# Padding the routing operands of a mixture-of-experts layer from 33 to 128 rows

## The chip, the cores and the metric

One Trainium2 chip, all 8 cores, each with 2 of the 16 sequences of 128 tokens; the cores don't talk to each other. The time is device microseconds of the slowest core, as the median over runs. TensorE does matmuls (PE; its weight loads are PEld), VectorE is DVE, ScalarE is ACT, GpSimd is POOL, SyncE is SP, which issues all loads.

## The reference, cut to what matters

Two decoder layers, each attention, a gated long convolution and a layer of experts, every part added to the running `x`. The part that the change touches is the first layer's experts (E = 16 experts of 176 hidden rows, top 6, and one shared expert of 352 rows):

```python
probs = softmax(xf @ gate_w.T)
_, idx = top_k(probs + gate_b, TOP_K)
cw = einsum('tk,tke->te', take_along_axis(probs, idx), one_hot(idx, E))
# for each expert e
h = silu(xf @ W1.T + B1) * (xf @ W3.T + B3)
y = y + cw[:, e] * (h @ W2.T + B2)
# the shared expert has weight 1
z = silu(xf @ ws1.T + bs1) * (xf @ ws3.T + bs3) @ ws2.T + bs2
```

## The kernel before

Each core holds its T = 256 tokens for the whole program, and five engines run five instruction streams written out by hand, tied together by semaphores; an engine never passes an instruction that waits. The stages come in this order: attention 0, convolution 0, experts 0, attention 1, convolution 1, experts 1. Products need near-float32 accuracy, so each operand is split into a high and a low part (ACT copies the high part, L120; DVE or POOL subtracts it for the low part, L124) and each product is three matmuls (L108 to L110).

**Experts 0.** The 16 experts and the shared one are laid end to end and cut into 13 slots of 256 hidden rows; a slot is two units of 128 rows (the last unit has 96), 25 units numbered 0 to 24. What follows is named by unit:

- hidden(n): 12 matmuls on PE, two sums of 128 x 256 tokens, gate and up (`hidden_sums`).
- spread(n): one matmul on PE, L1186 (`unit_weights`). It gives every hidden row the routing weight of its expert: the stationary operand is `picked`, a one-hot table whose rows are the 33 cells (16 for the high parts of the weights, 16 for the low, one that is always 1 for the shared expert), and the moving operand is `cellT`, the 33 cells by 256 tokens. Both have 33 rows.
- ACT applies silu (L1256), DVE multiplies gate and up with their biases (L1357) and then by the spread weight (L1370, "weigh"), ACT copies the high part (L120), POOL makes the low part (L124, `f_h_l`).
- out(n): 6 matmuls on PE that add the unit to two output sums (`output_sums`). It waits for the low part of unit n. Ahead of out(0) stand four matmuls with 33 rows (L1210) that add the output biases: `cellT` by `b2_h` and by `b2_l`.

From unit 2 on PE's stream is hidden(n+3), spread(n+2), out(n), over and over. Beside it run the weights of the slots to come: SP loads slot s+4, ACT splits slot s+3 (`in_h`, which waits until out of slot s-1 is done, as it takes that slot's buffer; `out_h`), and the low parts are shared: half of `in_l` and all of `out_l` on DVE, the other half of `in_l` on POOL. In between go pieces of later stages: 10 additions into the taps on DVE (L407, behind units 2 to 11) and products on POOL (L414, one a slot in slots 0 to 7).

**The table's way there.** In convolution 0 SP loads slot 2, then six small operands (L1082; the last and largest is `pick_raw`, the table), then slot 3. ACT waits for all six, splits them (`split_hi`), and only then copies `c_g`, which POOL needs for the skip term added to `x` (L1010, L1012), which DVE waits for ahead of the next norm; behind `c_g` ACT splits the weights of slots 1 and 2 and then keeps results of PE (L434, L449).

**The cells.** DVE makes the routing weights and writes them into `cell` (tokens by 33; L1340 to L1342), PE turns it with two transposes (L1231), ACT copies it to `cellT`.

Of the kernel before, what the change touches and what calls it, by code (L numbers as in the profile page):

```python
# [22 lines left out]
P = 128  # L23
# [95 lines left out]
def copy_hi(act, dst, src):  # L119
    return act.activation(dst, src, ACT.Copy)  # L120
# [6 lines left out]
class Core:  # L127


    def __init__(self, nc, stack, dram):  # L130
# [5 lines left out]
        self.ident = self.sbuf(stack, "ident_sb", [P, P])  # L136
        self.minus_half = self.sbuf(stack, "minus_half", [P, B])
        self.stats = self.sbuf(stack, "stats", [P, B, 6])
        self.mv = self.sbuf(stack, "mv", [P, B, 2])
# [914 lines left out]
class ExpertConstants:  # L1054


    def __init__(self, core, ctx):
        self.core = core
        cells = Layer0.cells
        self.picked = core.sbuf(ctx, "picked", [cells, Layer0.slots, HIDDEN], F32R)  # L1060
        self.bias = core.sbuf(ctx, "bias", [P, Layer0.slots, 2, NC])
        self.b2_raw = core.sbuf(ctx, "b2_raw", [cells, D])
        self.b2_h = core.sbuf(ctx, "b2_h", [cells, D], F32R)
        self.b2_l = core.sbuf(ctx, "b2_l", [cells, D], F32R)
        self.gate_b = core.sbuf(ctx, "gate_b", [P, Layer0.experts])
        layers = (Layer0, Layer1)
        self.r_raw = [core.sbuf(ctx, f"r_raw{k}", [P, DC, cfg.experts]) for k, cfg in enumerate(layers)]

        self.r_both = [core.sbuf(ctx, f"r_both{k}", [P, DC, 2 * cfg.experts], F32R) for k, cfg in enumerate(layers)]
        self.loaded, self.hi_done, self.lo_done = core.sems("consts_", "loaded hi_done lo_done")  # L1070

    def add_scratch(self, ctx):
        self.pick_raw = self.core.sbuf(ctx, "pick_raw", [Layer0.cells, Layer0.slots, HIDDEN])

# [35 lines left out]
def experts(core, ctx, ring, consts, sig, ahead, cfg):  # L1110
# [21 lines left out]
    if cfg.biased:  # L1132
        m = core.sbuf(ctx, tag + "m", [P, 2, T])
        c_h = core.sbuf(ctx, tag + "c_h", table, F32R)
        cell = core.sbuf(ctx, tag + "cell", [P, B, cfg.cells])
        cellT = core.sbuf(ctx, tag + "cellT", [cfg.cells, T], F32R)

# [20 lines left out]
    def tensor(pe, fill):  # L1158
# [69 lines left out]
        if cfg.biased:  # L1228
            pe.wait_ge(sig.cell_done, 1)
            for b in range(B):  # L1230
                last = pe.transpose(ps_cells[0:cfg.cells, b * S:(b + 1) * S], cell[:, b, :], ident[:, :])  # L1231
            last.then_inc(sig.turned, 1)
# [13 lines left out]
    def scalar(act, keep):  # L1246
# [24 lines left out]
        if cfg.biased:  # L1271
            act.wait_ge(sig.turned, 1)
            copy_hi(act, cellT[:, :], ps_cells[0:cfg.cells, 0:T]).then_inc(sig.cellT_done, 1)
        for i, unit in enumerate(units):
# [30 lines left out]
    def vector(dve):  # L1305
# [17 lines left out]
        def route():  # L1323
# [4 lines left out]
            if cfg.biased:  # L1328
# [9 lines left out]
                dve.tensor_tensor(c_h[:, :, :], prob[:, :, :], chosen[:, :, :], ALU.mult)  # L1338
                settle(dve.tensor_tensor(prob[:, :, :], prob[:, :, :], chosen[:, :, :], ALU.mult))
                dve.tensor_copy(cell[:, :, 0:E], c_h[:, :, :].bitcast(F32))  # L1340
                dve.memset(cell[:, :, 2 * E:cfg.cells], 1.0)
                dve.tensor_tensor(cell[:, :, E:2 * E], prob[:, :, :], c_h[:, :, :].bitcast(F32),  # L1342
# [312 lines left out]
def build(nc, dram, out):  # L1655
    with ExitStack() as stack:
# [19 lines left out]
        with nc.Block() as block:  # L1676
# [42 lines left out]
            @block.gpsimd  # L1719
            def _(pool):  # L1720
                a0.gpsimd(pool)
                c0.gpsimd(pool)
# [15 lines left out]
def pick(cfg):  # L1738

    table = np.zeros((cfg.cells, cfg.slots, HIDDEN), np.float32)  # L1740
    for s in range(cfg.slots):
# [49 lines left out]
def lay_out(inputs):  # L1791
# [28 lines left out]
    out["L0_b13"] = np.moveaxis(b13, 1, 0)  # L1820
    out["L0_b2"] = np.concatenate([a["L0_ffn_b2"], a["L0_ffn_b2"], a["L0_ffn_bs2"][None]])
    out["L0_routerT"] = a["L0_ffn_gate_w"].T
# [24 lines left out]
```

## Time and profile before

| | us |
|---|---|
| time, median of 3 runs | 247.87 (247.51 to 250.84) |
| profiled execution, first to last instruction, slowest core (core 5) | 245.5 |
| the other seven cores in it | 240.5 to 243.4 |
| what lies around the span, if that execution took the median | 2.4 |
| busy on core 5: PE / DVE / POOL / ACT | 217.9 / 177.0 / 151.0 / 127.7 |
| experts 0 on core 5, from the transposed cells to the last output | about 108.3 to 171.0 |

The profiled execution's own time is not listed apart from the three runs, so the table sets its span beside their median. A row of the timeline gives the start from the span's start, the length, the engine, the line and operation, output and inputs, the shape (for a matmul rows*columns of the stationary operand, then the moving one), and in brackets how long the engine had been idle and who ended that. Matmuls are pipelined, so their lengths overlap; what one costs PE in a stream is the distance from start to start. A row of the windows gives the stretch, its length, and the busy time of PE, PEld, DVE, ACT and POOL with the number of instructions, then the granted clock (1.00 is 2.4 GHz, 0.50 is 1.2 GHz), the share of the DMA engines and GB/s.

### The profile page before, as it was taken

Reading aid. Unit: us, or ns where it says so; the run is one execution under the profiler, and the core shown is the slowest. Engines: PE = TensorE matmul, PEld = TensorE weight load, DVE = VectorE, ACT = ScalarE, POOL = GpSimd, SP = SyncE. Lnnn points to the kernel's source line nnn. Section 1 sums busy time; section 2 is a strip of 40 time slices with the busy share of each in tenths; the row PEclk is TensorE's granted clock in tenths of the full one; section 3 lists DMA queues with packets and bytes.
Section 4 is the critical chain, followed back from the end, with each engine's and each line's share of the span. In section 5 each row is a group of like instructions: output and inputs, shape, how many; then the busy total and the mean of one; then the engine's idle time right before and its main releaser. Section 6 shows DMA issues by size and latency. Waiting matters only on the chain.

```text
span 245.5 us, 4478 instructions; the slowest of 8 cores (240.5 to 245.5 us)
## 1 busy us (share of the span) xinstructions
PE 217.9 (89%) x1513; PEld 194.7 (79%) x1513; DVE 177.0 (72%) x371; ACT 127.7 (52%) x303; POOL 151.0 (61%) x159
## 2 busy tenths in 40 slices
PE   1589999998959998879999999999977777999994
PEld 1479789998957987778899899898655766999994
DVE  1477876764696698576899976877396896657854
ACT  2444878566732382436665456665741223947631
POOL 1267797783964974938677776564144637366851
PEclk9959999999997999999999999999997999999999
DMA  5983897707604900070655445554003000343001
GB/s 112 228 272 57 241 392 208 240 0 235 250 0 103 241 3 0 11 250 0 199 137 179 131 128 140 192 167 151 0 0 128 3 0 0 131 128 128 3 0 44
DMA packets 16125, 29.65 MB, mean 121 GB/s; under 512 B 2342, under 2 KB 9287, under 8 KB 15815
## 3 DMA queue, kind: packets, MB, share of 16 engines
q1 hardware_dynamic: 16104, 29.38, 39.0%
q8 instruction: 12, 0.20, 0.3%
q14 instruction: 9, 0.07, 0.1%
HBM read 29.11 MB, written 0.26 MB: 120 GB/s over the span
## 4 chain that ended last, share of the span: by engine, by line
PE 67%; DVE 20%; issue 4%; ACT 4%; DMA 3%; POOL 1%; SPq 0%; DVEq 0%; POOLq 0%; ACTq 0%
PE bank L108 18%; PE bank L110 15%; PE bank L109 15%; DVE c_oT L1028 4%; PE bank L1186 3%; DMA a_w_raw<-in_L_attn_Wq 3%; PE bank L604 3%; DVE xn L202 3%; DVE taps_sb L407 2%; PE bank L612 2%; PE bank L1486 1%; DVE c_z L1592 1%; PE bank L594 1%; PE bank L601 1%; DVE c_oT L1630 1%
## 5 line engine op out<-in xcount | busy, mean ns | idle before, releaser
L124 POOL TENSOR_TENSOR f_h_l<-f_h,f_h_h 128x256 fp32r<-128x256 f32 x39 | 32.6, 837 | 33.8 <-ACT f_h_h L120 33.8
L108 PE MATMUL bank<-f_xT_h,in_h 128*128 128x256 f32 (+1 forms) x164 | 46.2, 281 | 0.0
L110 PE MATMUL bank<-f_xT_h,in_l 128*128 128x256 f32 (+1 forms) x164 | 46.0, 280 | 0.0
L109 PE MATMUL bank<-f_xT_l,in_h 128*128 128x256 f32 (+1 forms) x164 | 45.8, 280 | 0.0
L124 POOL TENSOR_TENSOR in_l<-in_raw,in_h 128x512 fp32r<-128x512 f32 x26 | 34.4, 1326 | 0.2 <-ACT in_h L120 0.2
L120 ACT ACTIVATE in_h<-in_raw 128x1024 fp32r<-128x1024 f32 x21 | 22.2, 1057 | 22.9 <-PE bank L110 22.9
L108 PEld LDWEIGHTS bank<-f_xT_h,in_h 128*128 128x128 f32 (+1 forms) x164 | 30.8, 188 | 0.1
L110 PEld LDWEIGHTS bank<-f_xT_h,in_l 128*128 128x128 f32 (+1 forms) x164 | 30.7, 187 | 0.0
L109 PEld LDWEIGHTS bank<-f_xT_l,in_h 128*128 128x128 f32 (+1 forms) x164 | 30.7, 187 | 0.0
L108 PE MATMUL bank<-out_h,f_h_h 128*128 128x256 f32 (+1 forms) x82 | 25.7, 313 | 0.5 <-ACT f_h_h L120 0.3
L124 DVE TENSOR_TENSOR out_l<-out_raw,out_h 128x512 fp32r<-128x512 f32 x16 | 23.9, 1492 | 0.1
L110 PE MATMUL bank<-out_h,f_h_l 128*128 128x256 f32 (+1 forms) x82 | 23.1, 282 | 0.0
L109 PE MATMUL bank<-out_l,f_h_h 128*128 128x256 f32 (+1 forms) x82 | 23.0, 280 | 0.0
L228 POOL TENSOR_TENSOR rstd<-vare,minus_half 128x1 f32<-128x1 f32 x12 | 6.5, 550 | 25.6 <-DVE vare L198 25.6
L124 DVE TENSOR_TENSOR in_l<-in_raw,in_h 128x512 fp32r<-128x512 f32 x16 | 11.1, 692 | 15.2 <-ACT in_h L120 15.2
L120 ACT ACTIVATE f_h_h<-f_h 128x256 fp32r<-128x256 f32 (+1 forms) x41 | 16.9, 413 | 9.1 <-DVE f_h L1370 5.7
L108 PEld LDWEIGHTS bank<-out_h,f_h_h 128*128 128x128 f32 (+1 forms) x82 | 15.4, 188 | 3.9 <-ACT f_h_h L120 0.8
L108 PE MATMUL bank<-a_w_h,a_xT_h 128*128 128x512 f32 (+1 forms) x32 | 12.8, 401 | 3.3 <-ACT a_xT_h L120 2.6
L109 PEld LDWEIGHTS bank<-out_l,f_h_h 128*128 128x128 f32 (+1 forms) x82 | 15.4, 188 | 0.0
L110 PEld LDWEIGHTS bank<-out_h,f_h_l 128*128 128x128 f32 (+1 forms) x82 | 15.4, 188 | 0.0
L166 PE MATMUL bank<-ident_sb 128*128 128x128 f32 x64 | 9.8, 306 | 4.9 <-DMA ident_sb<-in_ident 4.9
L770 POOL TENSOR_TENSOR a_qk<-a_rc,a_rs 128x640 f32<-128x640 f32 x7 | 10.9, 1554 | 4.4 <-DVE a_rs L854 4.4
(205 smaller groups left out, 629.5 us busy)
## 6 DMA issues: line engine op xcount, KB each, us to landing
in_raw<-in_L_in SPq DMA_DIRECT2D x21, 512.0 KB, 3.9
out_raw<-in_L_out SPq DMA_DIRECT2D x21, 256.0 KB, 4.7
taps_sb<-in_taps SPq DMA_DIRECT2D x2, 2048.0 KB, 11.5
a_w_raw<-in_L_attn_Wq SPq DMA_DIRECT2D x4, 512.0 KB, 7.1
a_wo_raw<-in_L_attn_Wo SPq DMA_DIRECT2D x4, 512.0 KB, 6.3
a_w_raw<-in_L_attn_Wk SPq DMA_DIRECT2D x4, 128.0 KB, 6.0
a_w_raw<-in_L_attn_Wv SPq DMA_DIRECT2D x4, 128.0 KB, 7.4
pick_raw<-in_pick SPq DMA_DIRECT2D x1, 429.0 KB
```

The source lines that it names most:

```text
L108: pe.matmul(out, lh, rh, start=start, stop=False, **more)
L109: pe.matmul(out, lh, rl, start=False, stop=False, **more)
L110: return pe.matmul(out, ll, rh, start=False, stop=stop, **more)
L120: return act.activation(dst, src, ACT.Copy)
L124: return eng.tensor_tensor(dst, src, hi.bitcast(F32), ALU.subtract)
L166: pe.matmul(bank[:, 0:P], self.ident[:, :], self.ident[:, :], start=True, stop=True)
L202: dve.tensor_scalar(self.xn[:, b, :], self.x[:, b, :], self.mv[:, b, 0:1], self.rstd[:, b:b + 1], ALU.subtract, ALU.mult).then_inc(self.xn ...
L228: pool.tensor_tensor(self.rstd[:, b:b + 1], self.vare[:, b:b + 1], self.minus_half[:, 0:1], ALU.pow).then_inc(self.rstd_done, 1)
L604: last = pe.matmul(s[:, h * S:(h + 1) * S], qkT[:, m % 2, h * HD:(h + 1) * HD], qkT[:, m % 2, GQ:GQ + HD], start=False, stop=h == REP - 1, ...
L770: pool.tensor_tensor(qk[:, :], rc[:, :], rs[:, :], ALU.add).then_inc(roped, 1)
L1028: dve.tensor_reduce(per_channel(oT, h - 1), z[:, (h - 1) % RING, :, :, :].rearrange("p a i j -> p a j i"), AX.X, ALU.add).then_inc(o_done, 1)
L1186: pe.matmul(ps_c[n % 2][0:R, 0:T], consts.picked[:, slot, c * P:c * P + R], cellT[:, :], start=True, stop=True).then_inc(sig.spread_done, 1)
```

## The change

The operands with 33 rows get 128, the new rows being zero: the table `pick0` and the biases `b2` are padded on the host and loaded as 128 rows, and the cells become a tile of 128 columns that lives through the whole program, so that its transposes give 128 rows. POOL clears that tile at the very start and sets its column of ones there; DVE's memset of that column in experts 0 goes, and DVE waits for POOL's instead.

```diff
+        self.cell = self.sbuf(stack, "cell", [P, B, P])
...
-        self.picked = core.sbuf(ctx, "picked", [cells, Layer0.slots, HIDDEN], F32R)
+        self.picked = core.sbuf(ctx, "picked", [P, Layer0.slots, HIDDEN], F32R)
...
-        self.b2_raw = core.sbuf(ctx, "b2_raw", [cells, D])
-        self.b2_h = core.sbuf(ctx, "b2_h", [cells, D], F32R)
-        self.b2_l = core.sbuf(ctx, "b2_l", [cells, D], F32R)
+        self.b2_raw = core.sbuf(ctx, "b2_raw", [P, D])
+        self.b2_h = core.sbuf(ctx, "b2_h", [P, D], F32R)
+        self.b2_l = core.sbuf(ctx, "b2_l", [P, D], F32R)
...
-        self.pick_raw = self.core.sbuf(ctx, "pick_raw", [Layer0.cells, Layer0.slots, HIDDEN])
+        self.pick_raw = self.core.sbuf(ctx, "pick_raw", [P, Layer0.slots, HIDDEN])
+
+    def clear_cell(self, pool):
+
+        pool.memset(self.core.cell[:, :, :], 0.0).then_inc(self.cell_cleared, 1)
+        pool.wait_ge(self.cell_cleared, 1)
+        pool.memset(self.core.cell[:, :, 2 * Layer0.experts:Layer0.cells], 1.0).then_inc(self.cell_set, 1)
...
-        cell = core.sbuf(ctx, tag + "cell", [P, B, cfg.cells])
-        cellT = core.sbuf(ctx, tag + "cellT", [cfg.cells, T], F32R)
+        cell = core.cell
+        cellT = core.sbuf(ctx, tag + "cellT", [P, T], F32R)
...
-                last = pe.transpose(ps_cells[0:cfg.cells, b * S:(b + 1) * S], cell[:, b, :], ident[:, :])
+                last = pe.transpose(ps_cells[:, b * S:(b + 1) * S], cell[:, b, :], ident[:, :])
...
-            copy_hi(act, cellT[:, :], ps_cells[0:cfg.cells, 0:T]).then_inc(sig.cellT_done, 1)
+            copy_hi(act, cellT[:, :], ps_cells[:, 0:T]).then_inc(sig.cellT_done, 1)
...
+                dve.wait_ge(consts.cell_set, 1)
                 dve.tensor_copy(cell[:, :, 0:E], c_h[:, :, :].bitcast(F32))
-                dve.memset(cell[:, :, 2 * E:cfg.cells], 1.0)
...
+                consts.clear_cell(pool)
                 a0.gpsimd(pool)
...
-    table = np.zeros((cfg.cells, cfg.slots, HIDDEN), np.float32)
+    table = np.zeros((P, cfg.slots, HIDDEN), np.float32)
...
+    out["L0_b2"] = np.concatenate([b2, np.zeros((P - len(b2), D), np.float32)])
```

The order of the instructions changes in two places. The first is the start of POOL's stream; before, `minus_half` is the constant that the first norm needs:

```order
L1719 UNCONDITIONAL_BRANCH
L795 MEMSET minus_half 128x2
L228 ISA
L228 TENSOR_TENSOR rstd<-vare,minus_half 128x1 x2
L124 TENSOR_TENSOR a_w_l<-a_w_raw,a_w_h 128x2x256
```

After, on the same engine:

```order
L1726 UNCONDITIONAL_BRANCH
L1078 MEMSET cell 128x256
L1080 MEMSET cell 128x2
L796 MEMSET minus_half 128x2
L229 ISA
L229 TENSOR_TENSOR rstd<-vare,minus_half 128x1 x2
L124 TENSOR_TENSOR a_w_l<-a_w_raw,a_w_h 128x2x256
```

Two memsets now stand ahead of POOL's first norm. The second place is DVE's stream where the cells are written (`f_c_h` holds the high parts of the weights, `f_prob` the weights); before:

```order
L1338 TENSOR_TENSOR f_c_h<-f_prob,f_chosen 128x32
L1339 TENSOR_TENSOR f_prob<-f_prob,f_chosen 128x32
L1340 COPY f_cell<-f_c_h 128x2x16
L1341 MEMSET f_cell 128x2
L1342 TENSOR_TENSOR f_cell<-f_prob,f_c_h 128x2x16
L1357 SCALAR_TENSOR_TENSOR f_m<-bank,bias,f_s 128x256 x2
```

After:

```order
L1345 TENSOR_TENSOR f_c_h<-f_prob,f_chosen 128x32
L1346 TENSOR_TENSOR f_prob<-f_prob,f_chosen 128x32
L1348 COPY cell<-f_c_h 128x2x16
L1349 TENSOR_TENSOR cell<-f_prob,f_c_h 128x2x16
L1364 SCALAR_TENSOR_TENSOR f_m<-bank,bias,f_s 128x256 x2
```

The memset is gone from between the copy and the subtraction. PE's stream keeps its order and its number of matmuls.

## Rows read from the trace of the kernel before

**Rows 1.** Cores of the profiled execution: span and mean granted TensorE clock

```profile
core 5: 245.5 us, clock 0.972
```

**Rows 2.** Windows, core 5, a stretch inside experts 0

```profile
126.00:132.00 6.00, 6.00 (x47) 5.49 (x47) 5.50 (x11) 3.66 (x7) 4.53 (x5) 1.00 0.50 137
```

**Rows 3.** Timeline of PE, around one spread matmul in experts 0

```profile
116.73 0.28 PE L110 MATMUL bank<-f_xT_h,in_l 128*128 128x256 f32 x1
116.95 0.38 PE L1186 MATMUL bank<-f_cellT,picked 33*128 33x256 f32 x1
117.26 0.39 PE L108 MATMUL bank<-out_h,f_h_h 128*128 128x256 f32 x1
117.48 0.28 PE L109 MATMUL bank<-out_l,f_h_h 128*128 128x256 f32 x1
117.60 0.28 PE L110 MATMUL bank<-out_h,f_h_l 128*128 128x256 f32 x1
```

**Rows 4.** Timeline of PE, last output sums, where 128 rows turn into 96

```profile
170.06 0.28 PE L110 MATMUL bank<-out_h,f_h_l 128*128 128x256 f32 x1
170.17 0.28 PE L108 MATMUL bank<-out_h,f_h_h 96*128 96x256 f32 x1
```

**Rows 5.** Timeline of PE, full-row matmuls ahead of and behind the first 33-row ones

```profile
109.86 0.28 PE L110 MATMUL bank<-f_xT_h,in_l 128*128 128x256 f32 x1
...
114.08 0.28 PE L110 MATMUL bank<-out_h,f_h_l 128*128 128x256 f32 x1
```

**Rows 6.** Timeline of DVE, experts 0: two slots' splits, and weigh of unit 9

```profile
122.09 0.69 DVE L124 TENSOR_TENSOR in_l<-in_raw,in_h 128x512 fp32r<-128x512 f32 x1 [0.55 <-ACT in_h L120]
...
127.31 0.69 DVE L124 TENSOR_TENSOR in_l<-in_raw,in_h 128x512 fp32r<-128x512 f32 x1 [0.40 <-ACT in_h L120]
...
131.71 0.42 DVE L1370 TENSOR_TENSOR f_h<-f_m,bank 128x256 f32<-128x256 f32 x1
```

**Rows 7.** Timeline of ACT, high part of unit 9

```profile
132.69 0.41 ACT L120 ACTIVATE f_h_h<-f_h 128x256 fp32r<-128x256 f32 x1
```

**Rows 8.** Timeline of POOL, low parts of units 9 and 10

```profile
133.18 0.85 POOL L124 TENSOR_TENSOR f_h_l<-f_h,f_h_h 128x256 fp32r<-128x256 f32 x1 [1.29 <-ACT f_h_h L120]
...
136.26 0.79 POOL L124 TENSOR_TENSOR f_h_l<-f_h,f_h_h 128x256 fp32r<-128x256 f32 x1
```

**Rows 9.** Timeline of PE, first matmul of out(10)

```profile
138.19 0.39 PE L108 MATMUL bank<-out_h,f_h_h 128*128 128x256 f32 x1
```

**Rows 10.** Timeline of PE, first matmul behind out(19), and first of out(23)

```profile
162.59 0.28 PE L108 MATMUL bank<-f_xT_h,in_h 128*128 128x256 f32 x1
...
169.40 0.36 PE L108 MATMUL bank<-out_h,f_h_h 128*128 128x256 f32 x1 [0.25 <-ACT f_h_h L120]
```

**Rows 11.** Timeline of ACT, the split of slot 13

```profile
162.84 1.06 ACT L120 ACTIVATE in_h<-in_raw 128x1024 fp32r<-128x1024 f32 x1 [2.22 <-PE bank L110]
```

**Rows 12.** Timeline of SP, the table's load

```profile
78.88 0.45 SPq L1082 DMA_DIRECT2D pick_raw<-in_pick  x1
```

**Rows 13.** Timeline of ACT, convolution 0

```profile
84.46 0.34 ACT L120 ACTIVATE r_both<-r_raw 128x32 fp32r<-128x32 f32 x2 [4.03 <-DMA pick_raw<-in_pick]
...
87.88 0.57 ACT L996 ACTIVATE c_g<-bank 128x512 f32<-128x512 f32 x1
...
94.06 0.38 ACT L434 ACTIVATE fold_w<-bank 128x256 f32<-128x256 f32 x1 [2.68 <-PE bank L426]
```

**Rows 14.** Timeline of POOL, the first norm and the skip term of convolution 0

```profile
5.70 1.07 POOL L228 TENSOR_TENSOR rstd<-vare,minus_half 128x1 f32<-128x1 f32 x2 [4.86 <-DVE vare L198]
...
92.60 1.28 POOL L1012 TENSOR_TENSOR x<-x,c_sk 128x512 f32<-128x512 f32 x1
```

**Rows 15.** Timeline of DVE, convolution 0's result added to x

```profile
96.33 0.75 DVE L183 TENSOR_TENSOR x<-x,bank 128x256 f32<-128x256 f32 x2 [0.60 <-PE bank L985]
```

**Rows 16.** Windows, core 5, the loads of convolution 0

```profile
78.00:82.00 4.00, 3.44 (x21) 2.71 (x21) 1.83 (x3) 1.15 (x3) 2.68 (x5) 1.00 1.04 297
82.00:86.00 4.00, 4.00 (x37) 4.00 (x37) 3.75 (x9) 1.54 (x4) 3.74 (x7) 1.00 0.71 215
```

More of the change, by code:

```diff
@@ L1058, in __init__ @@
         self.core = core
-        cells = Layer0.cells
-        self.picked = core.sbuf(ctx, "picked", [cells, Layer0.slots, HIDDEN], F32R)
+        self.picked = core.sbuf(ctx, "picked", [P, Layer0.slots, HIDDEN], F32R)
         self.bias = core.sbuf(ctx, "bias", [P, Layer0.slots, 2, NC])
-        self.b2_raw = core.sbuf(ctx, "b2_raw", [cells, D])
-        self.b2_h = core.sbuf(ctx, "b2_h", [cells, D], F32R)
-        self.b2_l = core.sbuf(ctx, "b2_l", [cells, D], F32R)
+        self.b2_raw = core.sbuf(ctx, "b2_raw", [P, D])
+        self.b2_h = core.sbuf(ctx, "b2_h", [P, D], F32R)
+        self.b2_l = core.sbuf(ctx, "b2_l", [P, D], F32R)
         self.gate_b = core.sbuf(ctx, "gate_b", [P, Layer0.experts])
@@ L1069, in __init__ @@
         self.r_both = [core.sbuf(ctx, f"r_both{k}", [P, DC, 2 * cfg.experts], F32R) for k, cfg in enumerate(layers)]
-        self.loaded, self.hi_done, self.lo_done = core.sems("consts_", "loaded hi_done lo_done")
+        self.loaded, self.hi_done, self.lo_done, self.cell_cleared, self.cell_set = core.sems(
+            "consts_", "loaded hi_done lo_done cell_cleared cell_set")
     def add_scratch(self, ctx):
-        self.pick_raw = self.core.sbuf(ctx, "pick_raw", [Layer0.cells, Layer0.slots, HIDDEN])
+        self.pick_raw = self.core.sbuf(ctx, "pick_raw", [P, Layer0.slots, HIDDEN])
[3 more added lines that the diff above has]
+        pool.memset(self.core.cell[:, :, 2 * Layer0.experts:Layer0.cells], 1.0).then_inc(self.cell_set, 1)
     def load(self, sp):
@@ L1820, in lay_out @@
     out["L0_b13"] = np.moveaxis(b13, 1, 0)
-    out["L0_b2"] = np.concatenate([a["L0_ffn_b2"], a["L0_ffn_b2"], a["L0_ffn_bs2"][None]])
+    b2 = np.concatenate([a["L0_ffn_b2"], a["L0_ffn_b2"], a["L0_ffn_bs2"][None]])
+    out["L0_b2"] = np.concatenate([b2, np.zeros((P - len(b2), D), np.float32)])
     out["L0_routerT"] = a["L0_ffn_gate_w"].T
```

## The prediction

> **What bounds the kernel now.** I read the list of cores first: core 5 sets the time, with a span of 245.5 us and a granted clock of 0.97 on average [rows 1]. Then the page's busy shares and its chain of waits, where the three lines of the split matmul (L108 to L110) lead and L1186, a single matmul per unit, stands high for how little it computes; so I went to the stage that holds it. The windows of experts 0 show PE busy all of the time at the full clock (1.00, that is 2.4 GHz), with DVE next (5.50 of 6.00 us), POOL at 4.53 and ACT at 3.66 [rows 2]. The waits of that stage say the same: PE waits for nobody between its first and last units, while ACT, POOL and DVE wait for PE or for one another. What PE's stream costs in this stage the kernel pays, and DVE has under a tenth to spare: that is where a saving on PE will run out.
>
> The timeline of PE then shows what a 33-row matmul costs. In a dense run starts lie 0.12 us apart. Around L1186 they lie 0.22, 0.31, 0.22 and 0.12 apart: from 116.73 to 117.60, that is 0.87 us for four steps which would take 0.47 at the dense pitch [rows 3]. So one such matmul costs 0.40 us more than a step of the stream, and more of it falls on the neighbours' starts than on its own. Is it the number of rows? The last unit has matmuls with 96 rows, and where 128 turns into 96 the next start is 0.11 later, no gap at all [rows 4]. So a short operand alone doesn't cost this; 33 rows do, on entering and on leaving. With 128 rows I expect the pitch of 0.12.
>
> **The change part by part.**
>
> *PE, if nothing else mattered.* There are 25 spread matmuls and four for the output biases. The first three spreads and the four biases stand between 109.86 and 114.08: 4.22 us for 25 steps, 2.95 at the pitch of 0.118, so 1.27 too much [rows 5]. The other 22 spreads stand alone, 0.40 each, 8.8. PE would save 10.1 us.
>
> *Where DVE and POOL stop it.* DVE works without a break from its first split of slot 3 (113.1) through unit 11, as the ten tap additions lie there; the only pauses up to its weigh of unit 9 at 131.71 are 0.55 and 0.40, both waits for ACT's `in_h`, which waits for PE [rows 6]. With PE faster both go. DVE's start moves only with the first spread, some 0.2 earlier by the gaps of rows 3 (an estimate). So weigh of unit 9 comes 1.15 earlier and no more. Behind it ACT's high part now starts 0.56 after weigh has ended (131.71 + 0.42), as it was held by `in_h` [rows 6, 7]; freed, it should follow within 0.06, 0.5 more. POOL then goes through the low part of unit 9, half a slot split, a product for a later stage and the low part of unit 10, from 133.18 to 137.05 without a pause [rows 8]; I leave these lengths as they are. The low part of unit 10 is thus done at 137.05 - 1.65 = 135.4, and out(10) can start at 135.5 where it started at 138.19 [rows 9]: a gain of 2.7, though PE alone would have been 5 ahead there. The rest PE spends waiting, in pieces: some 0.3 before out(0), near 1 before out(2), then a few tenths a slot while the additions last.
>
> *From there PE bounds again.* Without the additions a slot on DVE is 0.6 to 0.9 shorter, and PE has the longest slot. From out(10) to the end of out(19) stand nine more spreads and the tail of one: 9 x 0.40 + 0.1 = 3.7. Gain at 162.59: 6.4.
>
> *The end of the stage is tied to out(19).* When it is done (162.6) ACT splits slot 13 [rows 11], DVE subtracts, multiplies and weighs units 22 and 23 in one unbroken run, ACT and POOL make the two parts, and PE starts out(23) at 169.40 after a wait [rows 10]. That is 6.8 us of others' work; PE's own steps in between shrink by 1.2 and turn into wait. So the stage ends 6.4 earlier and not 7.6, and all that follows is chained to its end, so it moves along.
>
> *The table's load.* The table grows from 429 KB to 128/33 of it, 1664 KB, and stands on SP's queue ahead of slot 3 (not needed before 112) and behind slot 2, which it doesn't delay. It is issued at 78.88 and ACT goes on at 84.46 [rows 12, 13]. The stretches in which it runs move 297 and 215 GB/s [rows 16]: 1235 KB more take 4.3 to 5.9 us. From below the cost may be nothing, if 33 rows kept few of the DMA engines busy and 128 fill them all. ACT's own split keeps its length, as columns per row stay. Queued behind ACT's wait are `c_g`, the splits of slots 1 and 2 and PE's kept results. `c_g` is done at 88.45, POOL starts to use it at 91.25 and ends the skip term at 93.88, DVE asks for it at 96.33: 2.8 + 2.45 = 5.2 us of room [rows 13 to 15]. The kept results have 2.68 of idle time on ACT [rows 13], and PE comes to need the first of them when the convolution's result has been turned, just ahead of DVE's add at 96.33, so nearly 1.9 us after it is made [rows 13, 15]. I take 4.3 us, as the first figure is from the stretch in which the queue is full, and a cost of 0.2; with 5.9 us it is 0.7 to 1.4.
>
> *What I cost at nothing.* POOL's two memsets at the start lie in its 4.86 us of idle time before its first norm [rows 14]; were they longer than that (none of this size is in the trace, but POOL passes over 128 x 256 with two inputs in 0.85 [rows 8]), each us over would count in full. DVE's memset went between two operations of the routing chain: under 0.1 gained, and the wait in its place was satisfied 100 us ago. The two transposes now give 128 rows and ACT copies 128: their columns stay, below 0.1 either way. The bias split on POOL has room before the router needs it.
>
> *Sum.* -6.4 + 0.2 = -6.2 us. The profiled span of 245.5 becomes 239.3; with the 2.4 us around it that the median of 247.87 leaves, 241.7 us.
>
> **The rivals.**
>
> *PE's saving is had in full.* If DVE and POOL run faster once the phases shift (their operations have different lengths in different places, so they disturb each other), the gain is up to 10.1: 237.8 us. Against it: the end is tied to out(19) by a run of five engines' work, and the first units have no room.
>
> *DVE and POOL bound the second half as well.* If the slots without additions took DVE the 4.82 us that those with them take (from the split at 122.09 to the one at 127.31, less 0.40 of wait [rows 6]), PE's slot of 4.48 (38 steps of 0.118) would not be reached, and nine units gain 0.23 each and not 0.40: 2.7 + 2.1 = 4.8, with a late load 3.4. That gives 243.1 to 244.5. For it speaks DVE's 5.50 of 6.00 [rows 2]; against it the additions end at unit 11.
>
> *The rows don't matter.* Then what costs is a change of operand or bank, the gaps stay, and the time is 247.9 to 248.1. The row against it is the 96-row one, which changes operands as well and has no gap [rows 4]. By the Trainium skill (TensorE: Matmul & The Clock Gate, Why this matters for your kernels) a matmul with a contraction of 32 rows takes as long by itself as one with 128, so padding would buy nothing; by that rule the sum is +0.2 and the time 248.1. [...]
>
> *Slower: the table lands too late.* From issue to ACT going on are 5.6 us for 429 KB [rows 12, 13]. Were its bytes bound by its own queue and not by what all move, 3.88 times as many would take 21.7 us: 16.1 later, of which 5.2 are hidden, so 10.9 lost ahead of the routing on every core. Less the gain of 6.4 that is 4.5 slower: 252.4 us. It decides from a landing some 11.6 us later than now (5.2 + 6.4), near 96. Against it: the core moves 215 to 297 GB/s in that stretch [rows 16], and a part of the 5.6 us is spent behind slot 2's load.
>
> **How the numbers follow.** The forecast has a chance of 0.62, in a range of its own from 239.9 to 242.9: DVE's start may move by 0 to 0.5, the load cost 0 to 1.4. The full saving 0.12, the second half bound 0.16, rows don't matter 0.05, the late table 0.05. A measurement of this kernel can tell about 2% from no change, that is 5 us, 242.9 and 252.8. Faster by over that: 0.61 of the forecast, all of the full saving and 0.02 of the next, 0.75. Within: the rest, with most of the late table, 0.23. Slower: 0.02. The range that should hold the time 8 times in 10 goes from 238.9, into the full saving, to 244.4, near the end of the second rival.
>
> **What would show it.** Right: L1186 and its neighbours 0.12 apart in PE's timeline, no gaps left; waits of PE for `f_h_l` before out(2) and in the slots up to unit 10, and before out(23); out(10) starting 2.7 us nearer to the routing's end than now; ACT waiting some 4 us longer for the table, and DVE's add to x in convolution 0 not later. Wrong: gaps of 0.2 to 0.3 that stay around L1186 (rows don't matter); PE without waits (full saving); DVE without idle time past unit 12 (second half bound); DVE's add to x waiting for POOL, with ACT idle for over 9 us before the table (late table).

## The result and the profile after

The changed kernel takes 241.63 us (median of 4 runs, 240.85 to 243.22), the kernel before 248.23 us in the same measurement (4 runs, 247.51 to 250.84). The ratio is 0.9759, with a 95% interval from 0.9723 to 0.9796; it compares only executions in the faster of the chip's two states, so it isn't the quotient of the two medians. The forecast was 241.7 us; the direction and the size were right, and most of the steps. Two terms were mis-sized in opposite directions, and one of the waits was not foreseen.

The list of cores names core 2 as the slowest now; its span is 7.1 us shorter than that of [rows 1].

```profile
core 2: 238.4 us, clock 0.985
```

PE's timeline around a spread matmul of experts 0 (start and length in us) answers to [rows 3]:

```profile
118.22 0.29 PE L110 MATMUL bank<-f_xT_h,in_l 128*128 128x256 f32 x1
118.34 0.28 PE L1193 MATMUL bank<-f_cellT,picked 128*128 128x256 f32 x1
118.46 0.28 PE L108 MATMUL bank<-out_h,f_h_h 128*128 128x256 f32 x1
118.57 0.28 PE L109 MATMUL bank<-out_l,f_h_h 128*128 128x256 f32 x1
118.69 0.29 PE L110 MATMUL bank<-out_h,f_h_l 128*128 128x256 f32 x1
```

Read the starts, not the lengths. Four steps took 0.87 us and now take 0.47. The spread matmul itself went from 0.38 to 0.28, so its own length tells only a quarter of the 0.40 us. The rest was in the distances between the neighbours' starts, and in the next matmul's 0.39.

What PE gained it partly waits for. In the same timeline these are the rows on which the forecast's points rest (in brackets the idle time just ahead and what ended it):

```profile
116.12 0.36 PE L108 MATMUL bank<-out_h,f_h_h 128*128 128x256 f32 x1 [0.60 <-issue]
...
134.51 0.34 PE L108 MATMUL bank<-out_h,f_h_h 128*128 128x256 f32 x1
...
155.50 0.28 PE L108 MATMUL bank<-f_xT_h,in_h 128*128 128x256 f32 x1
...
160.79 0.36 PE L108 MATMUL bank<-out_h,f_h_h 128*128 128x256 f32 x1 [0.56 <-issue]
...
162.31 0.36 PE L108 MATMUL bank<-out_h,f_h_h 128*128 128x256 f32 x1 [0.59 <-ACT f_h_h L120]
```

They are out(2), out(10), the first matmul behind out(19), out(22) and out(23). In the middle of the stage no idle time is printed, as each wait is shorter than the matmul in flight; the window over six microseconds there shows instead that DVE, 5.50 of 6.00 in [rows 2], has become full:

```profile
130.00:136.00 6.00, 6.00 (x50) 6.00 (x51) 5.93 (x12) 4.44 (x9) 4.64 (x6) 1.00 0.55 202
```

PE's 6.00 here tells nothing of the waits, as a matmul of the stream lasts 0.28 us and the next one starts 0.12 later. That PE is no longer the one that sets the pace is seen in DVE's timeline, one slot with two additions and the next slot's first split, against [rows 6]:

```profile
120.80 0.68 DVE L124 TENSOR_TENSOR in_l<-in_raw,in_h 128x512 fp32r<-128x512 f32 x1
121.40 0.89 DVE L408 SCALAR_TENSOR_TENSOR taps_sb<-ident_sb,dcol,taps_sb 128x128 f32<-128x128 f32 x1
...
123.06 0.94 DVE L124 TENSOR_TENSOR out_l<-out_raw,out_h 128x512 fp32r<-128x512 f32 x1
...
125.38 0.69 DVE L124 TENSOR_TENSOR in_l<-in_raw,in_h 128x512 fp32r<-128x512 f32 x1
```

No bracket stands on the splits any more: both waits for `in_h` are gone, as forecast. One slot takes 125.38 - 120.80 = 4.58 us, against PE's 4.48 of bare matmuls.

The table's load, in ACT's timeline, answers to [rows 13]; it was issued at 78.44:

```profile
78.44 0.43 SPq L1089 DMA_DIRECT2D pick_raw<-in_pick  x1
```

```profile
88.68 0.34 ACT L120 ACTIVATE r_both<-r_raw 128x32 fp32r<-128x32 f32 x2 [8.71 <-DMA pick_raw<-in_pick]
89.22 2.96 ACT L120 ACTIVATE picked<-pick_raw 128x3328 fp32r<-128x3328 f32 x1
92.09 0.57 ACT L997 ACTIVATE c_g<-bank 128x512 f32<-128x512 f32 x1
```

ACT goes on 10.24 us after the issue instead of 5.58; its own split of the table takes 2.96 us with 33 rows and with 128. DVE's add of convolution 0's result still waits for PE on this core, and for the same 0.60 us as in [rows 15]; on core 0 the table came last, 11.42 us after its issue, and there the add waits for POOL:

```profile
95.86 0.75 DVE L184 TENSOR_TENSOR x<-x,bank 128x256 f32<-128x256 f32 x2 [0.60 <-PE bank L986]
```

```profile
96.90 0.42 DVE L184 TENSOR_TENSOR x<-x,bank 128x256 f32<-128x256 f32 x1 [1.36 <-POOL x L1013]
```

A table by stage over all eight cores tells the gain from noise, and the experiments are read by it too. "Head" runs from the table's issue to the start of DVE's last write of the cells, "experts 0" from there to the end of the last 96-row output matmul, "rest" from there to the end of the span; each is a mean in us over the cores, worked out from their timelines, with the cores' range where it matters. These are the writes, in DVE's timeline before on core 5 and now on core 2:

```profile
108.08 0.18 DVE L1342 TENSOR_TENSOR f_cell<-f_prob,f_c_h 128x32 f32<-128x32 f32 x1
```

```profile
107.61 0.19 DVE L1349 TENSOR_TENSOR cell<-f_prob,f_c_h 128x32 f32<-128x32 f32 x1
```

| | table issue until ACT goes on | head | experts 0 | rest |
|---|---|---|---|---|
| before | 6.27 (5.44 to 7.56) | 29.20 | 62.95 (62.90 to 62.98) | 73.80 |
| after | 9.73 (8.04 to 11.42) | 29.26 (29.14 to 29.20, core 0 29.90) | 56.36 (56.32 to 56.40) | 73.62 |

Experts 0 became 6.59 us shorter, within 0.1 us the same on every core. The median fell by 6.60. The other two stages moved by 0.2 at most. The table leaves out what lies ahead of the table's issue, and there the cores differ by more: they issue it at 73.7 to 78.9 us before and at 74.3 to 79.2 after (76.3 and 77.5 in the mean). The 1.1 between these means is not put down to the change: the kernel before with short additions (below), which has the same instructions up to there, issues it at 77.6 in the mean.

### The profile page after: what moved, and what is told of

Its sections match the earlier page's. It is cut to its first block, busy times and chain, and to the rows that moved or that the text cites. A ratio compares the mean times of both kernels' runs of the same rounds, so it can differ in the third digit from the quotient of the medians.

```text
span 238.4 us, 4480 instructions; the slowest of 8 cores (233.0 to 238.4 us)
## 1 busy us (share of the span) xinstructions
PE 208.9 (88%) x1513; PEld 191.2 (80%) x1513; DVE 174.6 (73%) x370; ACT 127.6 (54%) x303; POOL 150.4 (63%) x161
## 4 chain that ended last, share of the span: by engine, by line
PE 59%; DVE 21%; issue 5%; DMA 5%; ACT 4%; SPq 3%; POOL 1%; DVEq 0%; ACTq 0%; POOLq 0%
PE bank L108 15%; PE bank L110 14%; PE bank L109 14%; DMA a_wo_raw<-in_L_attn_Wo 5%; DVE c_oT L1029 4%; PE bank L605 3%; DVE xn L203 3%; DVE taps_sb L408 2%; PE bank L613 2%; DVE c_z L1599 1%; PE bank L1493 1%; PE bank L602 1%; DVE c_oT L1637 1%; PE bank L595 1%; PE bank L427 1%
## 5 line engine op out<-in xcount | busy, mean ns | idle before, releaser
L108 PE MATMUL bank<-out_h,f_h_h 128*128 128x256 f32 (+1 forms) x82 | 23.7, 289 | 2.0 <-issue 1.4
L124 DVE TENSOR_TENSOR out_l<-out_raw,out_h 128x512 fp32r<-128x512 f32 x16 | 21.1, 1322 | 0.1
L415 POOL TENSOR_TENSOR ahead_y<-ctxT_sb 128x256 f32<-128x256 f32 x16 | 13.2, 839 | 1.3 <-DMA ctxT_sb<-in_ctxT 1.3
```

Of the source, the lines that this page charges most:

```text
L108: pe.matmul(out, lh, rh, start=start, stop=False, **more)
L124: return eng.tensor_tensor(dst, src, hi.bitcast(F32), ALU.subtract)
L415: pool.tensor_tensor(self.y[:, :, h * CW:(h + 1) * CW, :], by_first(of_head), by_second(of_head), ALU.mult).then_inc(self.pairs_made, 1)
```

## The experiments

The theory: a matmul with few rows costs its neighbours 0.40 us on entering and leaving; after the change DVE and POOL hold experts 0 up to unit 10, then PE its middle, and its end is tied to out(19). Rivals: the gain came from something else that the change did (the memsets, the moved wait, the larger tiles); a saving on PE is had in full; DVE and POOL bound the whole stage; the later table costs time. Ratios are against the kernel before, with 95% intervals; edits are cut to what matters and, where nothing else is said, made on the changed kernel.

### How many rows it takes: 64 and 65

All padded operands and the table have 64 rows, and in the second kernel 65 in their place:

```diff
-        self.cell = self.sbuf(stack, "cell", [P, B, P])
+        self.cell = self.sbuf(stack, "cell", [P, B, 64])
...
-        self.picked = core.sbuf(ctx, "picked", [P, Layer0.slots, HIDDEN], F32R)
+        self.picked = core.sbuf(ctx, "picked", [64, Layer0.slots, HIDDEN], F32R)
...
-        cellT = core.sbuf(ctx, tag + "cellT", [P, T], F32R)
+        cellT = core.sbuf(ctx, tag + "cellT", [64, T], F32R)
...
-                last = pe.transpose(ps_cells[:, b * S:(b + 1) * S], cell[:, b, :], ident[:, :])
+                last = pe.transpose(ps_cells[0:64, b * S:(b + 1) * S], cell[:, b, :], ident[:, :])
```

> The changed kernel with 64 rows in place of 128. Theory (matmuls with up to 64 rows are run in another mode than those with more, and PE's stream pays on entering and on leaving it): nothing is gained, the gaps around the spread matmul stay at 0.22, 0.31, 0.22, and experts 0 (from the last write of the cells to the end of the last output sum) takes 62.9 to 63.1 us as before; ratio to the kernel before 0.996 to 1.004. Rival (each missing row costs its share): 64 rows get about a third of the way, the stage takes about 61; ratio 0.992. Rival (the other edits made the gain: the cleared tile, the memset that went from DVE): the stage takes 56.4, ratio 0.976.

> The changed kernel with 65 rows, one more than the other run. Theory: no gaps, the stage takes 56.3 to 56.5 us as with 128 rows; the table of 845 KB lands some 1.4 us later than that of 33 rows and not 3.5; ratio 0.971 to 0.979. Rival (rows count by their share): within 0.3 us of 64 rows, ratio 0.99.

With 64 rows 248.02 us, ratio 1.0041 [1.0000, 1.0081], experts 0 62.90 us: all of the gain is gone. With 65 rows 241.44 us, ratio 0.9765 [0.971, 0.982], experts 0 56.34 us: all of it is there. PE's timelines, first of 64 rows and then of 65:

```profile
124.07 0.28 PE L110 MATMUL bank<-f_xT_h,in_l 128*128 128x256 f32 x1
124.29 0.38 PE L1193 MATMUL bank<-f_cellT,picked 64*128 64x256 f32 x1
124.60 0.39 PE L108 MATMUL bank<-out_h,f_h_h 128*128 128x256 f32 x1
124.82 0.28 PE L109 MATMUL bank<-out_l,f_h_h 128*128 128x256 f32 x1
124.94 0.28 PE L110 MATMUL bank<-out_h,f_h_l 128*128 128x256 f32 x1
```

```profile
123.09 0.28 PE L110 MATMUL bank<-f_xT_h,in_l 128*128 128x256 f32 x1
123.22 0.28 PE L1193 MATMUL bank<-f_cellT,picked 65*128 65x256 f32 x1
123.34 0.28 PE L108 MATMUL bank<-out_h,f_h_h 128*128 128x256 f32 x1
123.45 0.28 PE L109 MATMUL bank<-out_l,f_h_h 128*128 128x256 f32 x1
123.57 0.28 PE L110 MATMUL bank<-out_h,f_h_l 128*128 128x256 f32 x1
```

Steps of 0.22, 0.31, 0.22 and 0.12 at 64 rows, 0.13, 0.12, 0.11 and 0.12 at 65. It is a step between 64 and 65 rows, not a cost per missing row. One part missed: at 65 rows the load was expected 1.4 us later than at 33 and came 3.2 later (9.43 us from the issue against 6.27), as late as at 128 rows (9.73); at 64 rows it took 7.98. These are means of one execution each, and loads of the same 128 rows had means from 8.89 to 10.17 in other runs. So the load hardly goes by its bytes alone. The traces show one part of it, in the table's packets of 13312 bytes, one a row: at most 12 or 13 are in flight at once with 33 rows, 14 to 16 with 65, and 17 to 19 with 64 and with 128, and one takes 0.8 us with 33 rows, 0.9 with 65, 1.0 with 64 and 0.5 with 128 (changed kernel) in the median. What sets these, the runs don't settle.

### Everything of the change, but the matmuls read 33 rows

```diff
-            pe.matmul(ps_c[n % 2][0:R, 0:T], consts.picked[:, slot, c * P:c * P + R], cellT[:, :], start=True,
+            pe.matmul(ps_c[n % 2][0:R, 0:T], consts.picked[0:33, slot, c * P:c * P + R], cellT[0:33, :], start=True,
...
-                        pe.matmul(out, cellT[:, tile], w[:, :], start=clears, stop=False, skip_group_check=True)
+                        pe.matmul(out, cellT[0:33, tile], w[0:33, :], start=clears, stop=False, skip_group_check=True)
```

> The changed kernel, loads, tiles and transposes with 128 rows, but the spread and bias matmuls use the first 33 of them. It has the cost of the change without its gain. Theory: the stage takes 62.8 to 63.1 us, ACT goes on 9.7 us after the table's issue as in the changed kernel, and that wait is hidden on most cores: ratio 0.998 to 1.004. Rival (the larger load costs what the sum had as its upper end, 1.4 us): ratio 1.006.

It took 247.72 us, ratio 0.9999 [0.9955, 1.0043], with experts 0 at 62.92 us and the gaps back. So the big table, the memsets at the start, the moved wait and the 128-row transposes together change nothing that these runs can tell. The larger load, 8.89 us here, is hidden: the head is 29.16 us against 29.20.

### The additions nearly taken off DVE

Of the ten tap additions each covers one column instead of 128. That leaves out most of the skip term of convolution 1 in ten heads.

```diff
-            near = self.taps[:, h, 0:P]
-            dve.scalar_tensor_tensor(out=near, in0=self.core.ident[:, :], scalar=self.dcol[:, h:h + 1], in1=near,
+            n = P if h < EARLY_SKIPS else 1
+            near = self.taps[:, h, 0:n]
+            dve.scalar_tensor_tensor(out=near, in0=self.core.ident[:, 0:n], scalar=self.dcol[:, h:h + 1], in1=near,
```

On the changed kernel, and then the same edit on the kernel before:

> The changed kernel, with DVE's ten additions into the taps in experts 0 cut to one column each, so part of the skip term of convolution 1 is left out for ten heads; it takes some 0.7 us a slot-half from DVE and nothing from PE. Theory (DVE and POOL behind it hold PE up to unit 10): PE's small waits in slots 4 to 7 go, out(10) comes about 1 us earlier, the stage takes 55.2 to 55.6 us against 56.4; ratio 0.969 to 0.975. Rival (PE alone bounds the stage already): 56.3 to 56.4, ratio 0.976.

> The kernel before with the same ten additions cut to one column (part of convolution 1's skip term is left out for ten heads). Theory (before the change PE alone bounds experts 0, DVE has room): the stage takes 62.8 to 63.0 us as before, so what the cut bought behind the change (56.4 to 55.9) it doesn't buy here. Rival (DVE's work costs PE something at any pace): 62.3 to 62.6.

On the changed kernel: 241.97 us, ratio 0.9784 [0.9704, 0.9864], where 0.969 to 0.975 had been expected. Experts 0 takes 55.86 us, 0.5 less than with the full additions, where 0.8 to 1.2 had been expected; the time does not show it. On the kernel before, a single run of 247.69 us, experts 0 62.95 us, not changed at all. So DVE has something to say only since the change, which is the theory; but less of it goes than was priced: from out(2) to out(10) only the waits of 0.1 a slot could go, and they did, while the 0.7 us before out(2) stayed. DVE's timeline with the short additions:

```profile
121.06 0.69 DVE L124 TENSOR_TENSOR in_l<-in_raw,in_h 128x512 fp32r<-128x512 f32 x1
121.67 0.22 DVE L409 SCALAR_TENSOR_TENSOR taps_sb<-ident_sb,dcol,taps_sb 128x1 f32<-128x1 f32 x1
...
122.65 1.67 DVE L124 TENSOR_TENSOR out_l<-out_raw,out_h 128x512 fp32r<-128x512 f32 x1
124.25 0.56 DVE L409 SCALAR_TENSOR_TENSOR taps_sb<-ident_sb,dcol,taps_sb 128x1 f32<-128x1 f32 x1
...
125.57 0.69 DVE L124 TENSOR_TENSOR in_l<-in_raw,in_h 128x512 fp32r<-128x512 f32 x1
```

The slot is 4.51 us and not 4.58. The additions got shorter (0.22 and 0.56 in place of 0.89 and 0.69), but `out_l` went from 0.94 to 1.67: it now falls beside POOL's split of the same slot's other half (122.47 to 123.77). What DVE saves at one place it loses at the other. But a slot now takes about PE's 4.48 of bare matmuls, so a still faster DVE would not have made these slots shorter.

### One instruction out of the run that ties the end

DVE's low part of slot 13's output weights stood between the units 21 and 22; it is put behind the low parts of the last units:

```diff
-            if c == 0 and s0 < slot <= LAST_SPLIT:
+            held = cfg.biased and slot == LAST_SPLIT
+            if c == 0 and s0 < slot <= LAST_SPLIT and not held:
...
+        if cfg.biased:
+            ring.split_out_lo(dve, LAST_SPLIT + 2)
```

> The changed kernel, with DVE's split of slot 13's output weights (1.7 us, not needed before experts 1) moved from between units 22 and 23 to behind the last unit. Theory (the stage's end is tied to out(19) by ACT's and DVE's run, in which that split stands): out(23) comes 1.0 to 1.3 us earlier, PE's two waits of 0.8 shrink, the stage takes 55.1 to 55.4 us against 56.36. Rival (PE's waits there are only the pipeline's latency): 56.3.

Experts 0 takes 55.33 us, 1.03 less, as expected. In the changed kernel the row that was moved is the first of these two (DVE, between out(19) and out(23)), and the second is where it stands here:

```profile
158.31 1.79 DVE L124 TENSOR_TENSOR out_l<-out_raw,out_h 128x512 fp32r<-128x512 f32 x1
```

```profile
162.05 0.68 DVE L124 TENSOR_TENSOR out_l<-out_raw,out_h 128x512 fp32r<-128x512 f32 x1
```

Start to start, less the pitch, PE's waits before out(22) and out(23) fell from 0.72 and 0.75 to 0.29 and 0.15 (core 4). The end of the stage was tied to DVE's run behind out(19), and taking one operation from that run pays at once. The single time, 242.93 us, tells nothing of one microsecond.

### The wait before out(2)

POOL's products for convolution 1 go one slot later, so that out(2) has its low part sooner:

```diff
-            if c == 1 and CH // 2 + slot < CH:
+            if cfg.biased and c == 1 and 1 <= slot <= CH // 2:
-                ahead.pairs(pool, [CH // 2 + slot])
+                ahead.pairs(pool, [CH // 2 + slot - 1])
```

> The changed kernel, with POOL's eight products for a later stage moved from slots 0 to 7 to slots 1 to 8, so that the low part of unit 2 no longer stands behind one. PE's wait before out(2), 0.88 from start to start, goes or nearly so. Theory (DVE's unbroken run up to unit 11 sets out(10)): the time is spent again in waits up to unit 10 and the stage takes 56.1 to 56.4 us. Rival (that wait is on the path of the whole stage): 55.6 to 55.7.

A miss: experts 0 takes 56.49 us, not less than 56.36 (one run, 242.94 us). PE's wait before out(2), start to start less the pitch, fell from 0.76 to 0.17, but the one before out(4) rose from nothing to 0.7, in PE's timeline of core 1:

```profile
121.46 0.36 PE L108 MATMUL bank<-out_h,f_h_h 128*128 128x256 f32 x1 [0.54 <-issue]
```

So POOL's product was not the only one late. The low part of unit 4 is the last of an unbroken run on POOL (low part of unit 3, half a split, a product, low part of unit 4, from 117.56 to 121.35), and that run starts when DVE has weighed unit 3 (116.61) and ACT has copied it. DVE's run holds unit 4 in this way. The wait moved by two units.

### All of it together, and the table waited for later

The next kernel joins the two edits and gives each slot one addition in place of two, to take DVE's load out of the first half:

```diff
-            if cfg.biased and 2 <= n < 2 + CH - EARLY_SKIPS:
-                ahead.add_skip(dve, [EARLY_SKIPS + n - 2])
+            if cfg.biased and n % 2 == 0 and 2 <= n <= 2 * (CH - EARLY_SKIPS):
+                ahead.add_skip(dve, [EARLY_SKIPS + n // 2 - 1])
```

> The changed kernel with three moves together: the products one slot later, slot 13's output split behind the last unit, and the ten additions one a slot (units 2, 4, ... 20) and not two a slot in five slots. Nothing is left out. Theory (of the 10.1 us that PE alone would save, 6.6 were had; the rest are waits for DVE and POOL in these three places): the stage takes 53.8 to 54.6 us, 2 us less than the changed kernel; ratio to the kernel before 0.963 to 0.971. Rival (the waits come back elsewhere): the stage takes 55.2 or more, ratio 0.973.

A miss again: experts 0 takes 55.54 us where 53.8 to 54.6 had been expected, and no less than with `out_l` moved alone. PE's wait before out(4) stays, at 0.66, as the addition behind unit 2 still stands ahead of the weigh of unit 3; and the last addition, behind unit 20, now lies near the tied end, where PE waits 0.52 before out(22) and not 0.29 as with `out_l` moved alone. The time is 241.78 us, ratio 0.9797 [0.972, 0.9874], where 0.963 to 0.971 had been expected.

So in the next one the ten additions stay together but begin one unit later, with the two moves kept. Besides, ACT splits the table only behind the weights of slots 1 and 2, with a semaphore of its own for the table's load, and DVE waits for that split ahead of the routing:

```diff
-            if cfg.biased and 2 <= n < 2 + CH - EARLY_SKIPS:
-                ahead.add_skip(dve, [EARLY_SKIPS + n - 2])
+            if cfg.biased and 3 <= n < 3 + CH - EARLY_SKIPS:
+                ahead.add_skip(dve, [EARLY_SKIPS + n - 3])
...
-        act.wait_ge(self.loaded, 16 * 6)
+        act.wait_ge(self.loaded, 16 * 5)
...
+    def split_pick(self, act):
+        act.wait_ge(self.pick_loaded, 16)
+        copy_hi(act, self.picked[:, :, :], self.pick_raw[:, :, :]).then_inc(self.pick_split, 1)
...
+            dve.wait_ge(consts.pick_split, 1)
```

> The changed kernel with four moves, nothing left out: slot 13's output split behind the last unit, POOL's products one slot later, the ten additions behind units 3 to 12 (one unit later), and ACT splitting the table behind the weights of slots 1 and 2 (with a semaphore of its own) and not ahead of the skip term's copy. Theory (out(4) is set by DVE's run to the weigh of unit 3 and POOL's run behind it, so both must give way): PE's waits before out(2) and out(4) shrink from 0.88 and 0.76 to 0.3 or less each, the stage takes 54.3 to 54.9 us, and from the table's issue to the cells are 29.1 to 29.2 us on every core, also where the table lands late; ratio 0.964 to 0.972. Rival (a wait taken away comes back a unit or two later, as in the run before): the stage takes 55.3 to 55.6.

Experts 0 takes 54.78 us (54.76 to 54.81), as expected: 1.58 less than in the changed kernel. The time is 241.05 us, ratio 0.9731 [0.9698, 0.9764], where 0.964 to 0.972 had been expected.

The last has the moved `out_l` and the late split of the table, and neither of the other edits:

> The changed kernel with two moves: slot 13's output split behind the last unit, and ACT's split of the table behind the weights of slots 1 and 2. The stage takes 55.3 us as in the run with the first move alone. Theory (the larger table costs something only on cores where it lands late, as ACT stands before the skip term's copy): from the table's issue to the cells are 29.1 to 29.2 us on every core, where up to 30.6 were seen; ratio 0.967 to 0.974. Rival (what those cores lose is HBM or the queue, not ACT's order): single cores stay at 29.5 or more.

Experts 0 takes 55.33 us, and the head is 29.12 to 29.19 us on every core, where core 0 of the changed kernel had 29.90. It is not that the table came sooner: on core 3 it is issued at 78.62, and ACT, waiting for it, splits it 11.18 us later,

```profile
89.80 2.98 ACT L120 ACTIVATE picked<-pick_raw 128x3328 fp32r<-128x3328 f32 x1 [1.76 <-DMA pick_raw<-in_pick]
```

yet the head there is 29.13. So the 0.7 us came from ACT's order, the table's split ahead of `c_g`, and goes with it. In the kernels that keep that order, apart from the one with 64 rows (head 28.9), the cores show the price: where ACT goes on 10.7 us after the issue or sooner, the head stays at 29.2, and beyond that each us costs one (11.42 gives 29.90; 11.80 with 65 rows 30.26; 12.17 with the short additions 30.62). The time is 240.49 us, ratio 0.9743 [0.9708, 0.9779], where 0.967 to 0.974 had been expected.

The last two are shorter than the changed kernel in the stages that they touch, but their times can't be told from its 0.9759 [0.9723, 0.9796]: the intervals overlap. One reason is the spread of some 5 us between the cores ahead of the table's issue, whose cause isn't settled here. Another can be seen in the rest of the program, which none of these edits touches. It takes 73.2 or 74.4 us on most cores of all kernels, but 76 to 77.6 on one to three cores of six of them (65 rows, short additions, late `out_l`, late products, all together, moved additions). In the profiled execution of each of the six the slowest core, which sets the time, is one of these. The windows of two cores of the kernel with all three edits, in attention 1 and where the routing of experts 1 and its first hidden sums stand, first core 6 (rest 76.2) and then core 7 (rest 73.2), begin 16 and 36 us behind the end of experts 0 on either core; the granted clock is the third number from the end:

```profile
177.70:181.70 4.00, 3.98 (x16) 3.20 (x14) 2.34 (x8) 0.38 (x1) 0.55 (x1) 0.57 0.58 197
197.70:201.70 4.00, 4.00 (x24) 3.94 (x24) 2.35 (x15) 3.25 (x7) 1.40 (x2) 0.62 0.39 111
```

```profile
176.36:180.36 4.00, 3.96 (x28) 3.29 (x27) 2.50 (x9) 1.54 (x4) 1.10 (x2) 1.00 0.56 197
196.36:200.36 4.00, 4.00 (x36) 4.00 (x36) 2.54 (x15) 3.59 (x9) 0.36 (x2) 1.00 0.62 201
```

PE is as busy in both, but core 6 has most of these eight microseconds at the level of 1.2 GHz and gets 16 and 24 matmuls through where core 7 does 28 and 36. In the 4 us ahead of the first window PE is busy 1.87 us on both. What sends one core there and not the other isn't shown. Whether a shorter experts 0 makes it likelier stays open too, though in these single executions it befalls 12 of the 64 cores of the kernels with a shorter experts 0 and none of the 32 of the four in which it takes 62.9 us.

## Why the prediction was right, point by point

**The price of the rows: right, and shown.** 0.40 us per lone spread was read from the neighbours' starts; the gaps go with 65 and 128 rows and stay with 33 and 64, while everything else of the change alone does nothing. The rival that rows don't matter is out. By the Trainium skill (TensorEngine Tiling (Array Packing), Key Properties) changing the tiling mode drains the array. The gaps on both sides of the short matmul, 0.22 and 0.31 us at 64 rows and gone at 65, agree with that; that a mode is what changes between 64 and 65 rows, no run here shows. The rule weighed in the prediction, by the Trainium skill (TensorE: Matmul & The Clock Gate, Why this matters for your kernels), is that a matmul of 32 rows takes as long by itself as one of 128. None stands by itself here, so no run tests that; the 248.1 us worked out from it are out, as the cost lies between neighbours.

**DVE and POOL in the first ten units: right in kind, mis-sized.** From the routing's end (DVE's last write of the cells) out(10) starts at 26.90 us (134.51 - 107.61) where it started at 30.11 before (138.19 - 108.08): a gain of 3.2, and 2.7 had been predicted. The step that failed is "So weigh of unit 9 comes 1.15 earlier and no more". From the cells' write it came 1.61 earlier (131.71 - 108.08 = 23.63 before [rows 6], 129.63 - 107.61 = 22.02 now):

```profile
129.63 0.42 DVE L1377 TENSOR_TENSOR f_h<-f_m,bank 128x256 f32<-128x256 f32 x1
```

The start of DVE's first split (0.2) and the two waits for `in_h` (0.95) went as predicted. What was not foreseen is that DVE's slot itself went from 4.82 us to 4.58, twice 0.24. What POOL does behind weigh kept its length (from the low part of unit 9 to that of unit 10, 3.87 before, 3.81 now). These are DVE's addition and `out_l` and POOL's split `in_l` of one slot before (core 5):

```profile
122.70 0.34 DVE L407 SCALAR_TENSOR_TENSOR taps_sb<-ident_sb,dcol,taps_sb 128x128 f32<-128x128 f32 x1
...
123.81 1.63 DVE L124 TENSOR_TENSOR out_l<-out_raw,out_h 128x512 fp32r<-128x512 f32 x1
```

```profile
123.60 1.29 POOL L124 TENSOR_TENSOR in_l<-in_raw,in_h 128x512 fp32r<-128x512 f32 x1
```

and this is POOL's split in the slot of DVE's rows from 120.80 on (core 2 of the changed kernel):

```profile
122.11 1.34 POOL L124 TENSOR_TENSOR in_l<-in_raw,in_h 128x512 fp32r<-128x512 f32 x1
```

`out_l` overlapped POOL's split for 0.4 us where it had lain beside 1.1 of its 1.3, and took 0.94 instead of 1.63; the addition ahead of it, now beside all of POOL's low part of a unit and not only its start, lengthened from 0.34 to 0.89. Start to start that is -0.70 and +0.56. Another 0.08 is no shorter operation: where DVE needn't wait, its next operation starts 0.34 us behind the start of weigh and not at its end, 0.42 behind, from which the pause of 0.40 is counted.

This is the mechanism of the rival "PE's saving is had in full", with 0.5 us of the 3.9 that it would have brought. The waits came where they were expected: 0.41 us before out(0), 0.76 before out(2), and up to unit 10 only 0.1 to 0.2 a slot (start to start, less the pitch).

**PE bounds again from out(10): nearly right.** From out(10) to the end of out(19) the gain is 24.40 - 20.99 = 3.4 us, of the 3.7 predicted: about half of the missing 0.3 is in three short gaps left in PE's stream, behind the first matmuls of out(10), out(12) and out(16) (0.06, 0.02 and 0.08), and the rest in the price, as a spread cost 0.38 to 0.39 there before the change and not 0.40. The rival that DVE and POOL bound the second half would have had 2.1; its sign, DVE without idle time past unit 12, didn't come, as DVE waits for `in_h` again, the first time here (core 2):

```profile
138.91 0.69 DVE L124 TENSOR_TENSOR in_l<-in_raw,in_h 128x512 fp32r<-128x512 f32 x1 [0.29 <-ACT in_h L120]
```

The two misses, +0.5 and -0.3, make 6.6 where the sum had 6.4.

**The end is tied to out(19): right.** From the end of out(19) to out(23) are 6.81 us before (169.40 - 162.59, [rows 10]) and 6.81 after (162.31 - 155.50), to the hundredth, though PE's own steps in between shrank by 1.2. The kernel with `out_l` moved shows that DVE's run is what ties it. But PE's wait there is split: 0.72 before out(22), which wasn't forecast, and 0.75 before out(23), which was.

**The table: right on most cores.** Its wait grew by 3.5 us in the mean and by 4.7 on the slowest core, where 4.3 had been taken. The 5.2 us of room was right: 5.58 + 5.2 is 10.8 us from the issue, and the cores show 10.7. So seven cores lost nothing, and core 0 lost 0.7, which cost nothing of the time, as another core was slower. The late-table rival (a landing 16 us later) is out: the most was 11.42 us after the issue. Only its sign, an add waiting for POOL with ACT idle for over 9 us, appeared on core 0. That 4.3 came out near is in part luck: 65 rows took about as long as 128, so bytes over a rate was hardly the mechanism.

**What was costed at nothing: right.** POOL's memsets of the cells take 0.31 and 0.10 us, and its first norm starts at 4.7 to 5.3 us on the cores, where it started at 4.6 to 5.7.

**The sum.** -6.59 in experts 0 against -6.4, nothing against 0.2 for the load, and -6.60 in the median against -6.2. That the time came within 0.1 us of the forecast is luck: the errors +0.5 and -0.3 partly cancel, and the gain was 0.4 greater from a median before that was 0.4 higher in this measurement (248.23 against 247.87). That the median fell by just what the stage lost is chance as well: by the ratio the gain is some 6.0 us (0.0241 of 248.23).

## What to carry to other kernels

In a dense stream of 128-row matmuls look for lone ones with few rows (33 and 64 were measured here), and read their price from the starts of the matmuls on both sides; 65 rows were enough here, so the operand need not grow to 128. When a change takes time out of the bounding engine, find the point of the stage from which other engines' work runs in one chain to its end (here out(19)) and count the gain only up to there. And an operation's length on DVE holds for what POOL does beside it (`out_l` 0.94 or 1.63 us), so a shift of phase changes the lengths too.

## What the runs showed of the hardware that was not expected

- The same DVE operation, the low part over 128x512, took 0.68 us where POOL was idle beside it, 0.94 where POOL's split overlapped it for 0.4, and 1.63 to 1.80 where it lay beside nearly all of that split. In four rows of these kinds (123.81 before; 123.06 and 158.31 after; 122.65 with the short additions) it ended 0.55 us after POOL's split, so all but 0.13 us of the overlap was lost to DVE. A one-column addition took from 0.21 to 0.77.
- The load of the table took 6.27, 7.98, 9.43 and 9.73 us from issue to use, in the mean of one execution each, for 33, 64, 65 and 128 rows.
- The program's rest, the same work on every core, took about 73.2, 74.4 or 76 to 77.6 us. On the cores looked at, the granted clock stayed at 1.00 for the first, up to the last 4 us, fell in one stretch for the second (0.57 over 4 us on core 2 of the changed kernel) and in two for the third (0.57 and 0.62 over 4 us on core 6 above).
